# VectorE's taps of a fresh chunk come one transposed copy later in the slot of a state-space stage

## What was changed

In the loop over the slot's four copies, the taps of `soon[c]` stood behind copy c. Now those of `soon[c - 1]` stand behind copy c, and those of the last one behind all four copies. The number of operations and all waits stay. In slots without `soon[2]` and `soon[3]`, the two chunks' taps stand behind the second and the third copy.

```diff
                     for c in range(CQ):
                         if u:
                             keep(*u, c)
-                        if soon[c] is not None:
-                            taps(w[0], soon[c])
+                        if c and soon[c - 1] is not None:
+                            taps(w[0], soon[c - 1])
+                    if soon[-1] is not None:
+                        taps(w[0], soon[-1])
                     if w:
                         taps(w[0], late[0])
                     if u:
```

## The program it belongs to

```python
proj = x @ W_in.T + b_in                     # gate | h, B, C | dt
xp = jnp.pad(hBC, ((0, 0), (K - 1, 0), (0, 0)))
conv = sum((xp[:, i:i + S, :] * conv_w[:, i] for i in range(K)))   # K = 4 taps
hBC = jax.nn.silu(conv)
h, Bm, Cm = ...
h = h * dt[..., None]                        # 32 heads of 64
...
y = (Y_diag + Y_off).reshape(B_, -1, H, P) + D_res
g = y * jax.nn.silu(gate)
g = g * jax.lax.rsqrt(jnp.mean(g * g, axis=-1, keepdims=True) + EPS) * norm_w
return g @ W_out.T + b_out
```

## The kernel as it stood

| what | value |
|---|---|
| median of 3 runs | 2529.09 us (2527.31 to 2533.21) |
| the profiled execution's own time | 2522.09 us |
| its span | 2520.4 us |
| PE busy in the span | 2166.0 us (86%) |
| DVE, ACT, POOL busy in the span | 1612.9, 1167.8, 1402.0 us |
| PE busy between 300 and 1500 us | 1138.58 of 1200 us |
| DVE, ACT, POOL busy there | 944.81, 822.09, 874.52 us |
| PE's idle time there ahead of the transposes, ended by a copy | 16.7 us, 42 times |
| granted clock there | 0.99 |

### Profiler output for the unedited kernel

The page is one execution under the profiler, slowest core; times in us unless marked ns, Lnnn a source line. Parts: engine busy times, 40 slices in busy tenths (PEclk is TensorE's granted clock), DMA queues, the critical chain, the costliest instruction groups (busy, mean ns, idle before and its releaser), DMA issues. The chain is left out here.

```text
span 2520.4 us, 40315 instructions
## 1 busy us (share of the span) xinstructions
PE 2166.0 (86%) x12164; PEld 1575.1 (62%) x12164; DVE 1612.9 (64%) x3418; ACT 1167.8 (46%) x2637; POOL 1402.0 (56%) x1300
## 2 busy tenths in 40 slices
PE   4048999999999999999999499978669879999991
PEld 2026777777777777777777388854434656666661
DVE  4978888888888888888887255547854532222223
ACT  2036777777777777777776022211023521111110
POOL 0315777777777777777777266655527223333320
PEclk9569999999999999999999799988879899999996
DMA  8744544554554554544543545447520053111115
GB/s 284 271 105 122 151 143 139 147 153 130 158 149 129 149 151 138 158 138 141 151 137 97 166 139 154 148 137 219 182 69 1 1 163 115 45 45 46 47 38 208
DMA packets 196622, 331.68 MB, mean 132 GB/s; under 512 B 60096, under 2 KB 132160, under 8 KB 196160
## 3 DMA queue, kind: packets, MB, share of 16 engines
q1 hardware_dynamic: 159664, 242.71, 33.1%
q0 software_dynamic: 22016, 54.79, 6.7%
q10 hardware_dynamic: 14736, 31.61, 3.4%
HBM read 245.02 MB, written 83.85 MB: 130 GB/s over the span
## 5 line engine op out<-in xcount | busy, mean ns | idle before, releaser
L945 DVE SCALAR_TENSOR_TENSOR m_cv<-m_hp,conv,m_cv 128x256 f32<-128x256 f32 x864 | 416.6, 482 | 112.2 <-ACT m_cv L844 91.0
L1316 PE MATMUL e_u<-wup,e_xgT 128*128 x1152 | 426.5, 504 | 5.4 <-DVE e_xgT L1274 4.9
L1258 ACT ACTIVATE e_sil<-e_u 128x128 f32<-128x128 f32 (+1 forms) x216 | 82.9, 384 | 574.3 <-PE e_u L1316 574.3
L1033 PE MATMUL m_hp<-xnT,wpj 128*128 128x259 f32 x1152 | 304.9, 387 | 28.4 <-PEq L144 25.6
L771 POOL TENSOR_TENSOR m_er<-m_er,m_cT 128x1024 f32<-128x1024 f32 x128 | 301.8, 2358 | 45.6 <-DVE m_ar L952 45.6
L882 ACT ACTIVATE m_ar<-m_ar,m_ta 128x128 f32<-128x128 f32 x1024 | 318.8, 390 | 0.8
L1316 PEld LDWEIGHTS e_u<-wup,e_xgT 128*128 128x128 f32 x1152 | 204.9, 193 | 133.3 <-issue 114.6
L1041 PE MATMUL m_gp<-xnT,wpj 128*128 128x256 f32 x1024 | 268.2, 384 | 11.2 <-ACT m_gT L862 11.2
L1033 PEld LDWEIGHTS m_hp<-xnT,wpj 128*128 128x128 f32 x1152 | 214.5, 192 | 89.1 <-issue 47.7
L1092 PE MATMUL m_out<-wo,m_gT 128*128 128x256 f32 x1024 | 242.9, 380 | 0.0
L778 POOL TENSOR_TENSOR m_hdd<-m_hdt,m_tb 128x512 f32<-128x512 f32 x128 | 130.8, 1041 | 193.4 <-DVE m_hdt L960 193.4
(11 more groups left out here) (244 smaller groups left out, 3921.6 us busy)
## 6 DMA issues: line engine op xcount, KB each, us to landing
m_ar<-acum_rows_dram SPq DMA_DIRECT2D x512, 128.0 KB, 3.7
m_er<-eacum_rows_dram SPq DMA_DIRECT2D x128, 512.0 KB, 4.3
rows_by_slot<-blank_rows ACTq DMA_DIRECT2D x1, 18576.0 KB, 76.3
e_xg<-rows_by_slot SPq DMA_DIRECT2D x144, 129.0 KB, 2.2
m_xrow<-xn_rows SPq DMA_DIRECT2D x32, 512.0 KB, 4.8
j_yg<-y_rows SPq DMA_DIRECT2D x32, 512.0 KB, 4.3
xn_rows<-n_xn SPq DMA_DIRECT2D x16, 512.0 KB, 3.6
wup<-in_w SPq DMA_DIRECT2D x8, 1024.0 KB, 5.4
```

The costliest lines, as they stand in the source:

```text
L945: v_.scalar_tensor_tensor(o, hp[n % 2][:, j:j + BLK], conv[:, c, j:j + 1], o, ALU.mult, ALU.add).then_inc(tapped.sem, 1)
L1033: ins = mm(hp[n % 2][:, 0:PW], w_proj[:, kd, col:col + P], xpad[:, kd, ds(i * BLK, PW)], start=kd == 0, stop=kd == KD - 1)
L1316: ins = nc.tensor.matmul(u_ps[a.slot(2)][b][:, 0:width], xgT[:, a.slot(2), c, :], wup[:, c, ds(e * (2 * f) + b * width, width)], start=c = ...
```

## On the chip

Slower: a run takes 3.7% more time than it did.

| what | before | after |
|---|---|---|
| median of 8 runs | 2528.82 us (2524.92 to 2533.21) | 2622.30 us (2617.55 to 2627.09) |
| ratio | 1 | 1.0368, 95% interval 1.0356 to 1.0380 |
| the profiled execution's own time | 2522.09 us | 2625.71 us |
| its span | 2520.4 us | 2624.0 us |
| PE busy between 300 and 1500 us | 1138.58 us | 1102.74 us |

The change costs 93.5 us. The profiled execution of before was 6.7 us under its median and that of after 3.4 us over its own, so the two spans lie 103.6 us apart. Of these, 97.8 us lie ahead of TensorE's last product with the state in the state-space stage, which starts at 1381.8 us before and at 1479.6 after. From there to the end it is 1138.6 us before and 1144.4 after. The change touches nothing there, and the traces of the other four kernels have 1138.9 to 1143.6 us for it; what sets it within this band is not shown.

The account below looks back on a forecast made before the run. The prediction took TensorE as the limit of the state-space stage, busy 1138.6 of 1200 us. Its terms, 70 + 23 us and about zero, made 93 us of loss: 2621 us, range 2600 to 2640.

Parts of the forecast that it names:

- The circle in a block's first slot: Slot where a block begins: projections wait for later taps, the fifth comes 4.7 us later; 15 slots, about 70 us.
- A round: Block's first slot: projection to transpose 0.87 and 0.38 us, copy 0.42, taps 1.52; about 3.3 us against TensorE's 1.95.
- GpSimd's later start in the 32 slots with two fresh chunks and no new block on either side: Last copy there: GpSimd starts its product 1.0 us later; 0.7 us a slot left after slack, 23 us together.
- the slack ahead of the product: In those 32 slots, ahead of TensorE's product with the state: 0.3 us absorbs part of GpSimd's 1.0 us delay.
- Slots behind a block's start: The 16 slots after a block's start: transposes wait less for copies but GpSimd starts later; about zero.

## Looking back

### Why the time came out as predicted, with one term missing and one too large

The change made the kernel 93.5 us slower (2528.82 to 2622.30 us). The main cause is a circle between TensorE and VectorE in the slot where a block of tokens begins: each waits in turn for the other, and the fifth projection of the slot comes 4.6 us later. With the late taps in those slots alone the kernel took 85.7 us more than before; with them in all other slots alone, 7.3 us more.

The terms, in short: a block takes four slots. In a slot TensorE projects and transposes chunks, and VectorE copies four transposed chunks; between the copies it applies three taps of a convolution to each freshly projected chunk, four chunks in a block's first slot and two in the others. Slots are timed from their first matmul, which projects the gate.

- **The circle in a block's first slot, forecast at 4.7 us in 15 slots, 70 us: right.** There are two projection banks, so the third projection needs the first chunk's taps, which now stand behind the second copy; the next taps stand behind the third copy, which needs a transpose that stands on TensorE behind that third projection. A round was forecast at about 3.3 us; third, fourth and fifth projection start 3.31 and 3.30 us apart. Measured from the slot's first gate projection the fifth comes 4.61 us later than before (12.64 against 8.03 us). That the circle and not merely the later taps is the reason was shown by breaking it elsewhere: with the transposes ahead of the projections and the taps left late, 62.3 of the 93.5 us were gone, and 1.7 us of wait a block start were left.

- **Missed: the granted clock.** The sum priced the waits and took TensorE's work behind them at its old durations. After waits of 1.08, 1.08 and 1.95 us within one slot the granted clock fell to 0.50 in 14 of 15 block starts of the profiled run, and in the slot shown 16 products with the state took 1.97 instead of 1.09 us. Filling part of the waits with 75 matmuls that nobody reads left the circle as it was, kept the clock at full, and gave 21.8 us back. By the traces the 14 falls cost 23.7 us, 1.62 us each and 2.73 us in the first block. Nothing in the forecast stood for this.

- **Too large: GpSimd's later start in the 32 slots with two fresh chunks and no new block on either side, forecast at 0.7 us each, 23 us.** The mechanism was right: TensorE's second product with the state now waits for GpSimd, 0.27 us by the trace. The size was half: from the slot's first gate projection to that product it grew from 13.22 to 13.56 us, 0.34 us, about 11 us in all. Two parts of the step were off. It added the copy's 0.42 and the taps' 1.52 us, 1.94 us, but from one copy to the next, with taps between, it is 1.78 and 1.76 us: the rows overlap at their edges. So GpSimd started 0.74 us later (8.14 against 7.40 us behind the first gate projection), not 1.0. And the slack ahead of the product took up 0.40 us, not 0.3.

- **Slots behind a block's start, forecast at about zero: right in the sum, not in both parts.** The forecast had shorter waits for copies set off by a later start of GpSimd. TensorE's waits for copies did shrink (16.7 to 4.3 us in the stretch with 14 such slots), and the second product comes 0.40 us sooner. But GpSimd starts its work no later there, 8.87 us behind the first gate projection in both kernels. What takes 0.27 us back stands behind that product, where TensorE waits for GpSimd's folded squares: its weight load waits 0.83 us instead of 0.44. Net, such a slot gains 0.13 us.

That the forecast of 2621 us met 2622 is in part luck. Two errors of opposite sign, 22 to 24 us missing for the clock and 12 us too many for GpSimd, leave 10 to 12 us, and the rest of the way was closed by things that the forecast did not look at. In the stage the two traces lie 97.8 us apart: 68.8 us of waits in the 15 intervals with a block's first slot, 23.7 us for the clock, 7.1 us in all other intervals, and 1.96 us less because the changed kernel's first such product came sooner. The 7.1 us are already less than a full block's 0.55 us of growth would make in 15 blocks, 8.3 us, as one interval of the first block is 1.35 us shorter. Between these 97.8 us and the medians' 93.5 a remainder of 4.3 us stays open. How often the clock falls may be part of it: with the late taps in a block's first slot alone it fell in 10 of 15 blocks of the profiled execution, with the same waits; how many falls a median execution of the changed kernel has, no trace shows.

### What to carry to other kernels

Before moving work later on one engine, follow its buffers round. The moved work frees a bank for some instruction of the other engine. If what the moved work now waits for stands behind that instruction in the other engine's list, the two engines take turns, and each round costs the sum of all its links. Either order can be the one to mend: here the same late taps cost 93.5 us with each transpose behind a projection, and 30.7 us with it ahead, both against the kernel before; the transposes ahead with the taps in their old place were not measured. When TensorE gets several new waits close together, price the work behind them at the lower clock too.

### What the runs showed of the hardware that was not expected

- Three waits of 1.08, 1.08 and 1.95 us, with 2.2 and 1.35 us of matmuls between them, were followed by half the clock: granted 0.68 between 907 and 909 us, 0.50 between 909 and 911, 0.97 between 911 and 913. Three waits of 0.65 us in their places, with the added matmuls before them, left it at 1.00. In the kernel with transposes ahead, one wait of 1.07 us and small ones before it left the products at 1.09 us.
- The clock fell in some blocks and not in others of one execution, with the same waits: the interval is 25.47 us with the fall and 23.86 without it in the changed kernel.
- The fall isn't tied to the end of the wait. In ten blocks in a row of the changed kernel the projection behind the third wait took 2.10, 2.02, 1.92, 1.82, 1.71, 1.59, 1.47, 1.35, 1.24 and 1.14 us, where 1.14 is its time at the full clock. The lower clock thus began a little later in each block, and the interval was 25.46 to 25.48 us in all ten.
- Work without any use made the kernel faster: 75 matmuls in TensorE's idle time, 21.8 us less.
